# Who makes the first bfloat16 part of q and k from a stream's third batch on: ScalarE or GpSimd

### What is the reference?

```python
x = x + 0.5 * ffn(layernorm(x))      # ffn: x + msa(layernorm(x)), then x + moe_mlp(layernorm(x))
x = x + attn(layernorm(x))           # rotary q and k, 16 query heads, 4 key heads
x = x + 0.5 * ffn(layernorm(x))
# in each attention, all in float32:
scores = einsum('bhqd,bhkd->bhqk', q, k) * scale
out = einsum('bhqk,bhkd->bhqd', softmax(scores), v)
```

### What does the change do?

From a stream's third batch on (EARLY is 2), ScalarE makes the float32 copy alone. GpSimd makes the first bfloat16 part by a copy at the head of its chain of roundings, each link of which waits for the one before. In the rotary batches GpSimd then waits for its own rotation, not for ScalarE. The float32 copy waits for GpSimd's last rounding of the batch before in place of its stores, as it no longer writes the part that they send.

```diff
         def low_parts(eng, link, i, b):
 
             x = full(b, i)
+            if b >= EARLY:
+                link(eng.tensor_copy(part(b, i, 0), x))
             link(eng.tensor_tensor(x, x, part(b, i, 0), ALU.subtract))
             link(eng.tensor_copy(part(b, i, 1), x))
             eng.tensor_tensor(part(b, i, 2), x, part(b, i, 1), ALU.subtract).then_inc(s.lo[i], 1)
...
             if plan.ffn(b):
                 released(eng, "k" if i else "q", b)
+            elif b >= EARLY:
+                eng.wait_ge(s.roped, 2 * b + i + 1)
             else:
                 eng.wait_ge(s.hi, 2 * b + i + 1)
...
                 if not apart(b):
-                    stored(act, i, b)
+                    wait(act, s.lo[i], b)
                 ins = nc.scalar.activation(full(b, i), bank, ACT.Copy)
-                if plan.ffn(b):
+                if plan.ffn(b) and b < EARLY:
                     ins = nc.scalar.activation(part(b, i, 0), bank, ACT.Copy)
                 evacuated(ins, kind, b)
...
             def group(n, kt):
-                if kt == 0 and n % G == 2 and plan.has((n + 6) // G) and not plan.ffn((n + 6) // G):
+                if kt == 0 and n % G == 2 and n < 0 and not plan.ffn((n + 6) // G):
                     high_part(0, (n + 6) // G)
-                if kt == 0 and n % G == 3 and plan.has((n + 5) // G) and not plan.ffn((n + 5) // G):
+                if kt == 0 and n % G == 3 and n < 0 and not plan.ffn((n + 5) // G):
                     high_part(1, (n + 5) // G)
```

### What does the profiler show before the change?

One profiled execution on the slowest core, in us unless ns is written; L12 is line 12 of the kernel. 1 busy time (PEld: TensorE's weight loads), 2 busy tenths in 40 slices (PEclk: granted clock), 3 DMA queues, 4 the chain that ended last, 5 costly groups with the idle time before them and its releaser, 6 DMA issues.

```text
span 1445.0 us, 35424 instructions
## 1 busy us (share of the span) xinstructions
PE 1319.0 (91%) x12132; PEld 555.2 (38%) x12132; DVE 1160.8 (80%) x1906; ACT 1089.6 (75%) x2316; POOL 761.1 (53%) x1141
## 2 busy tenths in 40 slices
PE   3799999999989887999999989999999999998995
PEld 1123333333239872223333223323333333334895
DVE  6899999999945357988988879999998999994541
ACT  2588888888875563888888868888888888877563
POOL 5535466652237684755575465345455755324753
PEclk9799999999999996999999999999999999999998
DMA  2433322221112313321221122222222222111233
GB/s 82 130 107 97 90 81 74 81 83 47 31 37 73 108 54 115 97 56 48 68 68 57 46 64 72 69 57 57 58 68 59 64 63 74 43 26 43 82 114 114
DMA packets 102079, 103.21 MB, mean 71 GB/s; under 512 B 31600, under 2 KB 73648, under 8 KB 101904
## 3 DMA queue, kind: packets, MB, share of 16 engines
q1 hardware_dynamic: 74080, 60.55, 15.2%
q0 software_dynamic: 21216, 36.63, 8.8%
q10 hardware_dynamic: 6608, 3.79, 0.9%
HBM read 54.81 MB, written 44.01 MB: 68 GB/s over the span
## 4 chain that ended last, share of the span: by engine, by line
PE 46%; DVE 24%; ACT 12%; issue 9%; POOL 4%; DMA 2%; SPq 1%; DVEq 0%; ACTq 0%; POOLq 0%
DVE maxima L1307 19%; PE banks L925 12%; PE banks L912 9%; ACT work L1278 8%; PE banks L891 7%; PE banks L1668 4%; PE banks L1677 4%; PE banks L953 3%; PE banks L979 2%; ACT outT L1118 1%; PE banks L995 1%; DVE stats L1387 1%; POOL sorted_x L735 1%; POOL by_token L1651 1%; DMA by_token<-work 1%
## 5 line engine op out<-in xcount | busy, mean ns | idle before, releaser
L1307 DVE TENSOR_REDUCE maxima<-banks 128x2 f32<-128x1024 f32 x768 | 914.3, 1217 | 118.2 <-PE banks L891 109.2
L1278 ACT ACTIVATE work<-banks 128x512 f32<-128x512 f32 x1536 | 805.5, 602 | 58.5 <-PE banks L912 47.3
L912 PE MATMUL banks<-Q,K 51*128 51x512 bf16 x1536 | 508.5, 387 | 34.4 <-ACT work L1278 21.6
L891 PE MATMUL banks<-K,Q 48*128 48x512 bf16 x1536 | 495.1, 394 | 23.3 <-DVE maxima L1307 14.5
L925 PE MATMUL banks<-work,V 128*18 128x256 f32 x6144 | 482.8, 387 | 6.1 <-ACT outT L1118 2.5
L912 PEld LDWEIGHTS banks<-Q,K 51*128 51x128 bf16 x1536 | 115.3, 93 | 298.4 <-ACT work L1278 115.4
L925 PEld LDWEIGHTS banks<-work,V 128*18 128x18 f32 x6144 | 103.6, 96 | 261.9 <-issue 205.8
L891 PEld LDWEIGHTS banks<-K,Q 48*128 48x128 bf16 x1536 | 105.7, 94 | 152.4 <-issue 71.5
L586 POOL TENSOR_TENSOR full<-full,hi 128x512 f32<-128x512 f32 x40 | 46.2, 1156 | 178.8 <-ACT hi L1139 100.1
L1651 POOL DMA_INDIRECT by_token<-work x76 | 76.5, 1007 | 44.7 <-ACT work L1711 33.7
L1677 PE MATMUL banks<-w,work 128*128 x736 | 99.1, 278 | 0.6 <-ACT work L1711 0.6
(11 more groups left out here) (200 smaller groups left out, 1396.1 us busy)
## 6 DMA issues: line engine op xcount, KB each, us to landing
Q<-q_scratch SPq DMA_DIRECT2D x188, 96.0 KB, 2.2
q_scratch<-hi POOLq DMA_DIRECT2D x100, 128.0 KB, 3.2
K<-k_scratch SPq DMA_DIRECT2D x188, 48.0 KB
K<-k_scratch SPq DMA_DIRECT2D x188, 32.0 KB
k_scratch<-hi POOLq DMA_DIRECT2D x40, 128.0 KB
work<-sorted_x SPq DMA_DIRECT2D x76, 66.0 KB
w<-in_w SPq DMA_DIRECT2D x16, 256.0 KB
N<-by_token SPq DMA_DIRECT2D x14, 256.0 KB, 4.0
```

What stands on the lines that cost most here:

```text
L891: fill(nc.tensor.matmul(bank, q4[rows, n % SLOTS, j // 2, qt * P:(qt + 1) * P], k4[rows, n % SLOTS, j // 2, :], start=True, stop=True), "m ...
L912: nc.tensor.matmul(scp[place % EXPS][:, :], k4[rows, n % SLOTS, j // 2, kt * P:(kt + 1) * P], q4[rows, n % SLOTS, j // 2, :], start=True, ...
L1278: nc.scalar.activation(prob[:, kt, j ^ 1, :], scp[plan.scores[x] % EXPS][:, :], ACT.Exp, scale=SCALE).then_inc(s.probs, 1)
L1307: nc.vector.tensor_reduce(c.maxima[:, at:at + 9:8], c.banks[:, k * S:(k + 2) * S].rearrange("p (m n) -> p m n", m=2), AX.X, ALU.max).then_ ...
```

### What were the times without the change?

| what | value |
|---|---|
| time, median of 3 runs | 1447.89 us (1445.42 to 1450.14) |
| the profiled execution's own time | 1446.69 us |
| its span | 1445.0 us |
| TensorE (PE) busy | 1319.0 us (91%) |
| VectorE (DVE) busy | 1160.8 us (80%) |
| ScalarE (ACT) busy | 1089.6 us (75%) |
| GpSimd (POOL) busy | 761.1 us (53%) |
| chain that ended last | PE 46%, DVE 24%, ACT 12%, issue 9%, POOL 4% |

### What happened to the run time?

New time over old: 0.994, so faster.

The changed kernel took 1439.49 us (median of 6 runs, 1433.47 to 1441.82), the kernel before 1446.93 us beside it. The ratio is 0.994, with a 95% interval of 0.9924 to 0.9957: faster by about 0.6%.

The account below looks back on a forecast made before the run. No engine has much room in attention (TensorE busy 325.5 of 340 us), and ScalarE's bursts make TensorE wait. Half of ScalarE's 19.3 us, 9.5 us, comes back, GpSimd's casts cost nothing on the path: 1438.4 us, range 1428 to 1447.

Parts of the forecast that it names:

- ScalarE's relief: Attention streams: 40 bfloat16 copies leave ScalarE, 19.3 us at most, of which 9.5 us was expected as gain.
- nothing of GpSimd was expected on the path: GpSimd gains 40 casts of 0.61 us, 24.4 us and links; parts are wanted tiles later, so no cost or gain expected.
- GpSimd waited 128.5 us for ScalarE's copies: In 27 places before the change; taken to show GpSimd has room for the casts and starts earlier in rotary batches.
- The way to the other side: GpSimd's longer chain delays norms, TensorE waits about 0.7 us per batch, VectorE absorbs the relief: 1462 us; slower chance 0.07.
- half of the 19.3 us: ScalarE's 28 copies at 0.47 us and 12 rotary at 0.51 us; half of their time, 9.5 us, was to come back.
- the 11.2 us: Weight loads of the scores on TensorE waited this long for ScalarE's copies, in 20 places: the visible part of the relief.
- VectorE take part of it, above all at q: VectorE, nearly as full, ends TensorE's next wait instead, mostly at q, where it is late anyway; hence only half, 9.5 us.

### Why was the prediction right in its number and wrong in its cause?

The prediction of 1438.4 us (1428 to 1447) met 1439.49 us, but by luck: the sum behind it did not come from where it said. It counted on 9.5 us from ScalarE's relief and on nothing from GpSimd. The relief brought no net gain that the runs show, and a wait for GpSimd that the change removed brought 6.8 us at one place.

**The main cause.** In the kernel before, GpSimd waited 7.38 us in the last rotary batch until ScalarE rounded the rotated q. That pushed back all that GpSimd had still to do, and with it the norm of the third block's first batch. TensorE waited 5.35 us for it and then ran on a reduced clock (0.61 of full speed in the next 5 us); the two tiles of attention around this place took 28.45 us, and 21.63 us after the change. With only that norm moved ahead of the last k's roundings, and no copy taken from ScalarE, the kernel before became 0.4% faster (1441.9 us against 1448.27 us, ratio 0.996, 0.9945 to 0.9975). With the change made in the 12 rotary parts alone, where GpSimd no longer waits for ScalarE, it took 1437.29 us (ratio 0.9923, 0.9904 to 0.9943), the whole gain.

**The step that failed first: nothing of GpSimd was expected on the path.** The prediction saw that GpSimd waited 128.5 us for ScalarE's copies and that it would start earlier in the rotary batches, and it took this only as proof of room. It did not follow what stood behind those waits in GpSimd's order. The trace before held the answer. The chain of work that ended last ran through GpSimd there, from its roundings of the last rotary k to the end of the norm (841.89 to 857.48 us). And among what ended TensorE's idle time at the transposes of the normed batches, GpSimd's norm stood with 5.4 us:

```profile
L942 PE MATMUL banks<-ident,normed 128*128 128x128 f32 x96 | 17.3, 309 | 19.4 <-DVE normed L521 13.0 <-POOL normed L521 5.4 <-POOL normed L523 0.8
```

The same group after the change keeps only the 13.0 us of the program's opening:

```profile
L946 PE MATMUL banks<-ident,normed 128*128 128x128 f32 x96 | 16.9, 303 | 13.0 <-DVE normed L521 13.0
```

The way to the other side that the prediction named, TensorE waiting for a norm behind GpSimd's longer chain, was the right kind of wait, but with the wrong sign, and in each of 20 batches instead of one.

**The step that failed second: that half of the 19.3 us that ScalarE's copies take comes back, 9.5 us.** With GpSimd's work as in the changed kernel, but ScalarE still making 40 unread copies, the kernel took 1438.25 us, no slower than the 1439.49 us without them. With the change made in the 28 parts of the batches without rotation alone it took 1448.11 us (ratio 0.9997, 0.9983 to 1.0012), where the prediction's half would have been 6.6 us. The relief was felt in the rotary batches only, 1.7 us in the traces (3.40 us gained with it, 1.72 us without). Nor did most of the 11.2 us go away that the weight loads of the scores had waited for these copies. Together with their wait for the float32 copy these were 16.3 us before; after the change the wait for the float32 copy alone is 13.5 us.

**Where the relief went in the other batches.** The prediction let VectorE take part of it, above all at q. VectorE ended TensorE's next waits instead, but at k and not at q, and by another way. This is read from the traces, not tested by a run of its own. One k of the first stream before the change, VectorE, GpSimd and TensorE:

```profile
268.23 0.61 DVE L1319 TENSOR_TENSOR max_parts<-max_rest,max_parts 128x16 bf16<-128x16 f32 x1
```

```profile
267.65 1.15 POOL L586 TENSOR_TENSOR full<-full,hi 128x512 f32<-128x512 f32 x1 [3.47 <-ACT hi L1139]
```

```profile
268.20 0.39 PE L912 MATMUL banks<-Q,K 51*128 51x512 bf16 x1 [0.20 <-ACT work L1278]
...
268.97 0.23 PE L899 MATMUL banks<-ident_half,max_parts 128*32 128x128 bf16 x2
```

And after:

```profile
267.70 0.79 DVE L1323 TENSOR_TENSOR max_parts<-max_rest,max_parts 128x16 bf16<-128x16 f32 x1
```

```profile
267.31 1.15 POOL L588 TENSOR_TENSOR full<-full,hi 128x512 f32<-128x512 f32 x1
```

```profile
268.55 0.23 PE L903 MATMUL banks<-ident_half,max_parts 128*32 128x128 bf16 x2 [0.41 <-DVE max_parts L1323]
```

ScalarE did come to its exponentials 0.48 us sooner, counted from its copy of the weighted sums just before (265.71 us before the change, 265.19 us after), and TensorE's wait for them is gone. But VectorE's small subtraction ends when GpSimd's big one ends (268.84 and 268.80 before, 268.49 and 268.46 after). GpSimd's now stands behind the added cast, and ends 0.18 us later, counted from that same copy. TensorE, now earlier, waits 0.41 us for VectorE's result. This wait is found in all six such k of the first stream in the changed kernel and in the one with the 28 parts alone, and in none of the kernel before or of the one with the unread copies. Behind four of the six, in the same two kernels alone, TensorE waits another 0.54 us for VectorE's normalisation of the outputs. In all, TensorE's waits for these two results went from 2.7 to 7.4 us in the first stream.

**What held.** 12 + 12 + 16 copies left ScalarE, at 0.47 to 0.51 us each from start to start. GpSimd's casts took 0.61 us each, and it had the room: TensorE's waits for loads of q and k did not grow (3.9 and 0.5 us before, 3.8 and 0.2 us after). Its waits for the rows of the maxima, which VectorE prepares, grew from 0.6 to 2.2 us.

**What stays open.** The rotary batches gained about 1.7 us even with ScalarE's load kept. Waits of TensorE of 0.64 and 0.20 us for other norms are gone there, the rest was not traced. With the unread copies the first stream was 1.77 us shorter than before. At the six k, VectorE's subtraction then started 0.09 us ahead of GpSimd's and took 0.17 us. In the kernel before it started 0.58 us behind and took 0.60 us, in the changed kernel 0.40 us behind and 0.79 us. This fits, but it was not tested by itself.

### What carries over to other kernels?

When an engine off the critical path waits for a busier one, follow its own order to the end of the batch: what stands last in the queue may be what the critical engine waits for, if only once. Before pricing a change by the busy time it removes, look up who ended the critical engine's longest single waits. Here one wait of 5.35 us was worth more than 40 copies, and moving one call would have brought most of it.

### What did the runs show of the hardware?

Small subtractions of VectorE that begin while a big elementwise instruction of GpSimd runs end together with it. VectorE's subtractions of 128x16 elements with two SBUF inputs (the parts of the maxima) take 0.15 to 0.30 us as a rule. In the kernel before 45 of 192 took longer, up to 1.09 us, and every one of these ended 0.02 to 0.04 us after a GpSimd elementwise instruction of 128x512 did; the changed kernel has 45 as well, with the same ends. In neither trace did one that began during such a GpSimd instruction end before it. Where VectorE's began first, by 0.09 us in the kernel with the unread copies, it took 0.17 us, and GpSimd's ended 1.08 us after it. The Trainium skill, GPSIMD Engine Reference, section "1. Specifications", says that GpSimd's SBUF interfaces are shared with VectorE, with contention for VectorE instructions that have two SBUF inputs; these rows agree.

A wait of TensorE of 5.35 us was followed by a stretch of 5 us at a granted clock of 0.61. Its removal, and with it that of the slow stretch, brought more than its own length: 6.8 us in the changed kernel, 6.55 us with the norm alone moved.
